# A recurrence that multiplies only the change of its state on the chain, with the old states' products added ahead

### What does this kernel compute?

```python
def step(carry, xs):
    h, c = carry
    xi_t, xf_t, xg_t, xo_t = xs
    i_t = jax.nn.sigmoid(xi_t + h @ V_i)
    f_t = jax.nn.sigmoid(xf_t + h @ V_f)
    g_t = jnp.tanh(xg_t + h @ V_c)
    o_t = jax.nn.sigmoid(xo_t + h @ V_o)
    c_new = h * c + i_t * g_t
    h_new = o_t * jnp.tanh(c_new)
    return ((h_new, c_new), h_new)
...
x = x + _L0_gnn_ref(xn, edge_index, ...) + _L0_mix_ref(xn[None], ...)[0]
x = x + _L0_ffn_ref(_layernorm(x, axis=-1)[None], U_i, V_i, b_i, ...)[0]
```

### Which lines change?

- From round 1 on, every step multiplies on the chain only the change of the state since the round before (`news`, fp16, `Vhi` alone: 12 products). The products of the old state (fp16 rows `rows_h`, one contiguous row for each step, with `Vhi` and `Vlo`: 24 products) are added into PSUM ahead, behind the preload of the next step (`preload_old`).
- The change is formed by a second scan on VectorE (`go * tc - kept`) in place of the fp16 product; one scaling by -1 of the kept row and one product that writes the new row come in, and the subtraction that made `h_lo` goes.
- Short steps are only those of round 0 (72 steps); rounds 1 to 3 are full (240 steps).
- The gate inputs are kept as two fp16 parts: ScalarE stores the first, VectorE the rest. The preload is six fp16 products with an fp16 identity, whose moving operand has a stride of 81 elements, in place of three fp32 products of a contiguous row.
- The output gate's products come behind the preload of the next step and wait for the kept row.
- Signs are turned (`V` and the states are kept negated), and the first and last eight steps of a full round stand outside of TensorE's loop. Some names of semaphores are merged ahead of the recurrence.

```diff
...
-    COARSE = 7 * UN
...
-        xg = at32[:, 0:(L + 1) * 3 * GW].rearrange("p (t n) -> p t n", t=L + 1)
+        xg = at32[:, 0:o1].bitcast(FP16).rearrange("p (q b c t) -> p q b c t", q=2, b=3 * KH, c=CH)
...
-        tc = st[:, 5 * GW:6 * GW]
-        go = st[:, 6 * GW:7 * GW]
...
-        h_hi = st[:, 12 * GW:13 * GW].bitcast(FP16).rearrange("p (b n) -> p b n", b=2)
-        h_lo = st[:, 13 * GW:14 * GW].bitcast(FP16).rearrange("p (b n) -> p b n", b=2)
+        S2 = 2 * KH * (CH + 1)
+        o2 = 23 * GW + 2 * S2
+        factors_h = st[:, 23 * GW:23 * GW + S2].rearrange("p (n o) -> p n o", o=2)
+        terms_h = st[:, 23 * GW + S2:o2].rearrange("p (n o) -> p n o", o=2)
+        news = st[:, o2:o2 + S2].bitcast(FP16).rearrange("p (b n) -> p b n", b=2)
+
+        def chunks(ap, o, shift=0):
+
+            return ap.rearrange("p (k c) o -> p k c o", k=KH)[:, :, 1 - shift:CH + 1 - shift, o]
+
+        tc, go, old_h = chunks(factors_h, 1), chunks(terms_h, 0), chunks(terms_h, 1)
+        new_h = [news[:, b].rearrange("p (n o) -> p n o", o=2) for b in range(2)]
+
+        rows_h = st[:, o2 + S2:o2 + S2 + KH * (L + 1) * (CH + 1) // 2].bitcast(FP16) \
+            .rearrange("p (k t c) -> p k t c", k=KH, t=L + 1)
...
-            steps(1, 0, COARSE, False)
-            steps(1, COARSE, L, True)
+            steps(1, 0, L, True)
...
-                    dest = xg[:, 0:L, b * CH + TC * s:b * CH + TC * s + TC].rearrange("p t c -> p c t")
-                    nc.scalar.activation(dest, ps[n % 4][:, 0:TW].rearrange("p (c t) -> p c t", c=TC),
+                    nc.scalar.activation(gate_columns(s, b, 0), ps[n % 4][:, 0:TW].rearrange("p (c t) -> p c t", c=TC),
                                          ACT.Identity, bias=gcol[:, b // KH, b % KH:b % KH + 1]) \
                         .then_inc(S["g_stored"], 1)
...
-                        nc.scalar.activation(factors[:, :, 1], ps[2 + u % 2][:, 0:GW], ACT.Tanh) \
-                            .then_inc(S["gg_done"], 1)
+                        nc.scalar.activation(factors[:, :, 1], ps[2 + u % 2][:, 0:GW], ACT.Tanh)
                         act.wait_ge(S["ci_done"], n + (u + 1))
                         nc.scalar.activation(terms[:, :, 0], ps[u % 2][:, 0:GW], ACT.Sigmoid) \
                             .then_inc(S["gi_done"], 1)
                         act.wait_ge(S["co_done"], n + (u + 1))
-                        nc.scalar.activation(go, ps[4 + u % 2][:, 0:GW], ACT.Sigmoid) \
-                            .then_inc(S["go_done"], 1)
+                        nc.scalar.activation(go, ps[4 + u % 2][:, 0:GW].rearrange("p (k c) -> p k c", k=KH),
+                                             ACT.Sigmoid)
                         act.wait_ge(S["c_done"], n + (u + 1))
-                        nc.scalar.activation(tc, cell[:, (u + 1) % 2], ACT.Tanh).then_inc(S["tc_done"], 1)
+                        nc.scalar.activation(tc, cell[:, (u + 1) % 2].rearrange("p (k c) -> p k c", k=KH), ACT.Tanh,
+                                             scale=-1.0).then_inc(S["tc_done"], 1)
...
+            def gate_rests(s):
+
+                for b in range(3 * KH):
+                    n = s * 3 * KH + b
+                    dve.wait_ge(S["g_stored"], n + 1)
+                    nc.vector.scalar_tensor_tensor(
+                        out=gate_columns(s, b, 1), in0=ps[n % 4][:, 0:TW].rearrange("p (c t) -> p c t", c=TC),
+                        scalar=gcol[:, b // KH, b % KH:b % KH + 1], in1=gate_columns(s, b, 0),
+                        op0=ALU.add, op1=ALU.subtract).then_inc(S["g_rest"], 1)
...
+                    nc.vector.tensor_scalar(Vhi, Vraw, -1.0, None, ALU.mult).then_inc(S["v_hi"], 1)
+                    nc.vector.scalar_tensor_tensor(out=Vlo, in0=Vraw, scalar=-1.0, in1=Vhi, op0=ALU.mult,
+                                                   op1=ALU.subtract).then_inc(S["v_lo"], 1)
...
+            for q in range(2):
+                nc.vector.tensor_copy(xg[:, q, :, :, L], xg[:, q, :, :, 0]).then_inc(S["g_wrap"], 1)
...
-                        old, new = u % 2, (u + 1) % 2
-                        h_old = before[:, :, :, ds(j * UN + u, 1)].rearrange("p k c t -> p k (c t)")
-                        h_new = behind[:, :, :, ds(j * UN + u, 1)].rearrange("p k c t -> p k (c t)")
-                        nc.vector.tensor_tensor(kc(terms[:, :, 1]), h_old, kc(cell[:, old]), ALU.mult) \
+                        now, new = u % 2, (u + 1) % 2
+                        h_in = before[:, :, :, ds(j * UN + u, 1)].rearrange("p k c t -> p k (c t)")
+                        h_out = behind[:, :, :, ds(j * UN + u, 1)].rearrange("p k c t -> p k (c t)")
+                        kept = rows_h[:, :, ds(j * UN + (u + 1), 1), 1:].rearrange("p k t c -> p k (t c)")
+                        dve.wait_ge(S["h_f32"], n + (u + 1))
+                        nc.vector.scalar_tensor_tensor(out=kc(terms[:, :, 1]), in0=h_in, scalar=-1.0,
+                                                       in1=kc(cell[:, now]), op0=ALU.mult, op1=ALU.mult) \
                             .then_inc(S["hc_done"], 1)
                         dve.wait_ge(S["gi_done"], n + (u + 1))
                         dve.wait_ge(S["hc_done"], n + (u + 1))
...
                                                      factors.rearrange("p n o -> p (n o)"),
                                                      terms.rearrange("p n o -> p (n o)"),
                                                      0.0, ALU.mult, ALU.add).then_inc(S["c_done"], 1)
-                        dve.wait_ge(S["tc_done"], n + (u + 1))
-
-                        nc.vector.tensor_tensor(h_hi[:, new], go, tc, ALU.mult) \
-                            .then_inc(S["hhi_done"], 1)
-                        nc.vector.tensor_tensor(h_new, kc(go), kc(tc), ALU.mult) \
-                            .then_inc(S["h_f32"], 1)
-                        dve.wait_ge(S["h_f32"], n + (u + 1))
-                        nc.vector.tensor_tensor(kc(h_lo[:, new]), h_new, kc(h_hi[:, new]), ALU.subtract) \
-                            .then_inc(S["hlo_done"], 1)
+                        if full:
+                            m = (r - 1) * L + j * UN
+                            nc.vector.tensor_scalar(old_h, kept, -1.0, None, ALU.mult).then_inc(S["old_set"], 1)
+                            dve.wait_ge(S["old_set"], m + (u + 1))
+                            dve.wait_ge(S["tc_done"], n + (u + 1))
+                            nc.vector.tensor_tensor_scan(news[:, new], factors_h.rearrange("p n o -> p (n o)"),
+                                                         terms_h.rearrange("p n o -> p (n o)"),
+                                                         0.0, ALU.mult, ALU.add).then_inc(S["new_done"], 1)
+                        else:
+                            dve.wait_ge(S["tc_done"], n + (u + 1))
+                            nc.vector.tensor_tensor(chunks(new_h[new], 1), go, tc, ALU.mult) \
+                                .then_inc(S["new_done"], 1)
+                        nc.vector.tensor_tensor(h_out, go, tc, ALU.mult).then_inc(S["h_f32"], 1)
+                        if full:
+                            dve.wait_ge(S["preloaded"], m + (u + 1))
+                        nc.vector.tensor_tensor(kept, go, tc, ALU.mult).then_inc(S["h_kept"], 1)
...
-                        pe.wait_ge(S["g_stored"], n - 3)
+                        pe.wait_ge(S["g_rest"], n - 3)
...
-                row = xg[:, ds(t, 1), :].rearrange("p t n -> p (t n)")
                 for g in range(3):
-                    nc.tensor.matmul(ps[2 * g + u % 2][:, 0:GW], ident[:, :], row[:, g * GW:(g + 1) * GW],
-                                     start=True, stop=False, skip_group_check=True)
+                    for q in range(2):
+                        part = xg[:, q, g * KH:(g + 1) * KH, :, ds(t, 1)].rearrange("p b c t -> p b (c t)")
+                        nc.tensor.matmul(ps[2 * g + u % 2][:, 0:GW].rearrange("p (b c) -> p b c", b=KH),
+                                         ident_h[:, :], part,
+                                         start=q == 0, stop=False, skip_group_check=True)
+            def preload_old(u, row, first):
+                for b in range(3 * KH):
+                    bank, o = ps[b // KH * 2 + u % 2], b % KH * CH
+                    for k in range(KH):
+                        for w in (Vhi, Vlo):
+                            ins = nc.tensor.matmul(bank[:, o:o + CH], w[:, k, col(b)],
+                                                   rows_h[:, k, ds(row, 1), first:first + CH]
+                                                   .rearrange("p t c -> p (t c)"),
+                                                   start=False, stop=False, skip_group_check=True)
+                ins.then_inc(S["preloaded"], 1)
+            def step(r, j, u, full, shift=0, wrap=False):
+                n = r * L + j * UN - SKIP
+                t = j * UN + (u + 1)
+                def add(b):
```

(146 more changed lines are left out.)

### Where does the old version spend its time?

How to read it: one execution, slowest core, us unless ns; L and a number is a source line. 1 busy time by engine, 2 the same in 40 slices (tenths; PEclk the granted TensorE clock), 3 DMA queues, 4 the chain that set the end, 5 groups by cost and what they waited for, 6 DMA issues and landing times.

```text
span 1442.1 us, 35166 instructions
## 1 busy us (share of the span) xinstructions
PE 1319.2 (91%) x13103; PEld 991.4 (69%) x13103; DVE 788.1 (55%) x2408; ACT 453.2 (31%) x1661; POOL 23.9 (2%) x40
## 2 busy tenths in 40 slices
PE   4878886699999999999899999999999999999996
PEld 2445535544434444445568999999999999999995
DVE  5567699955241333215326666666555555555555
ACT  2223426600020012000474444444333333333331
POOL 1032000000000000000000000000000000000000
PEclk9988995599999999999995555555656665565566
DMA  6000000000000000000100000000000000000002
GB/s 189 1 1 1 1 15 1 1 1 0 8 8 0 0 1 0 0 0 0 44 1 0 0 0 1 0 0 1 1 1 0 0 0 0 2 0 0 0 0 72
DMA packets 14740, 12.71 MB, mean 9 GB/s; under 512 B 2169, under 2 KB 14429, under 8 KB 14685
## 3 DMA queue, kind: packets, MB, share of 16 engines
q1 hardware_dynamic: 14684, 11.99, 2.7%
HBM read 9.43 MB, written 2.56 MB: 8 GB/s over the span
## 4 chain that ended last, share of the span: by engine, by line
PE 71%; DVE 18%; ACT 6%; issue 3%; DMA 1%; DVEq 0%; SPq 0%; ACTq 0%
PE bank L1359 19%; PE bank L1303 18%; PE bank L1371 13%; PE bank L1118 10%; DVE rz L900 5%; PE bank L1347 4%; PE bank L1323 4%; DVE Yp L1046 4%; ACT Yp L596 2%; ACT Yp L587 2%; PE bank L1203 1%; DVE AT L1054 1%; DVE Yp L1052 1%; DVE Yp L1057 1%; ACT Yp L590 1%
## 5 line engine op out<-in xcount | busy, mean ns | idle before, releaser
L1359 PE MATMUL bank<-AT,ident 128*128 (+1 forms) x1878 | 443.2, 403 | 1.2 <-DVE AT L1026 1.2
L1359 PEld LDWEIGHTS bank<-AT,ident 128*128 128x128 f32 x1878 | 393.1, 304 | 1.7 <-DVE AT L1026 1.7
L1371 PE MATMUL bank<-Yp,rz 128*128 128x32 f16 x5952 | 296.0, 189 | 22.4 <-DVE Yp L1052 15.9
L1371 PEld LDWEIGHTS bank<-Yp,rz 128*128 128x128 f16 x5952 | 280.9, 107 | 38.2 <-DVE Yp L1052 23.6
L1303 PE MATMUL bank<-AT,Yp 128*128 (+2 forms) x1200 | 258.0, 376 | 2.4 <-DVE Yp L859 2.4
L1303 PEld LDWEIGHTS bank<-AT,Yp 128*128 (+1 forms) x1200 | 117.5, 98 | 144.3 <-issue 10.5
L1046 DVE TENSOR_TENSOR_SCAN Yp<-Yp 128x128 f32<-128x128 f32 x312 | 132.6, 425 | 140.6 <-ACT Yp L590 130.9
L1371 PE MATMUL bank<-Yp,Wd 128*128 128x32 f16 x2208 | 175.5, 186 | 0.0
L587 ACT ACTIVATE Yp<-bank 128x64 f32<-128x64 f32 x312 | 71.4, 229 | 316.2 <-PE bank L1371 316.2
L1371 PEld LDWEIGHTS bank<-Yp,Wd 128*128 128x128 f16 x2208 | 150.8, 106 | 0.0
L1118 PE MATMUL bank<-Wcat,hT 128*128 128x512 f32 (+1 forms) x320 | 124.9, 546 | 3.9 <-DVE X L867 3.9
(11 more groups left out here) (191 smaller groups left out, 1077.7 us busy)
## 6 DMA issues: line engine op xcount, KB each, us to landing
out<-X SPq DMA_DIRECT2D x4, 512.0 KB
X<-in_x SPq DMA_DIRECT2D x3, 640.0 KB, 5.8
Wcat<-in_L_gnn_Wf SPq DMA_DIRECT2D x4, 256.0 KB, 4.2
AT<-in_L_mix_Wqkv SPq DMA_DIRECT2D x1, 768.0 KB, 8.6
Wcat<-in_L_gnn_W SPq DMA_DIRECT2D x3, 256.0 KB, 5.1
Wd<-in_L_gnn_W SPq DMA_DIRECT2D x3, 256.0 KB, 5.7
AT<-in_src SPq DMA_DIRECT2D x1, 640.0 KB
AT<-in_dst SPq DMA_DIRECT2D x1, 640.0 KB
```

What stands on the lines that cost most here:

```text
L1359: nc.tensor.matmul(ps[2 * g + u % 2][:, 0:GW], ident[:, :], row[:, g * GW:(g + 1) * GW], start=True, stop=False, skip_group_check=True)
L1371: ins = nc.tensor.matmul(bank[:, o:o + CH], w[:, k, col(b)], h[:, u % 2, k * CH:(k + 1) * CH], start=False, stop=last and k == KH - 1, ski ...
```

### How fast was the old version?

| | |
|---|---|
| median of 3 runs | 1442.8 us (1439.8 to 1443.43) |
| the profiled execution, its own time | 1443.77 us |
| span of the profile | 1442.1 us |
| busy share: TensorE matmul, its weight loads, VectorE, ScalarE | 91%, 69%, 55%, 31% |
| chain that ended last, by engine | TensorE 71%, VectorE 18%, ScalarE 6%, issue 3% |
| the same, by line, largest | L1359 19%, L1303 18%, L1371 13%, L1118 10% |

### What happened to the run time?

Change in run time: +2.5%.

The changed kernel took 1477.05 us (median of 4 runs, 1473.92 to 1481.23) against 1441.3 us before: ratio 1.025, 95% interval 1.0218 to 1.0282. It is slower by 2.5%, where 1372 us was forecast. The profiled execution took 1477.87 us with a span of 1476.2 us, 34.1 us more than before.

A forecast was written before the change was run, and what follows sets the result against it. The loop through three engines, no longer TensorE, was to bound the recurrence: 72 x 1.73 + 240 x 1.92 = 585 us, 589 with turns, against 659. With about 1 us more gate stage the sum was 1374; predicted 1372 us, range 1338 to 1418.

The forecast's parts named there:

- A full step before is bound by TensorE, and the change takes TensorE off that limit: Recurrence, full steps: TensorE's 0.96 + 1.36 = 2.32 us bound each; after the change it needs about 1.28 us.
- Six fp16 products of 64 columns take 0.32 us: Preload on TensorE in a full step: six fp16 products take about 0.32 us in place of 1.36.
- the stride may double the preload: Preload's strided reads may double it, delaying the output gate and the cell's tanh, about 0.2 us in each full step.
- The loop runs through the input gate, 1.73 us in a short and 1.92 us in a full step: Recurrence: the loop through three engines becomes the limit; a 0.42 us scan replaces a 0.23 us product, adding 0.19 us.
- VectorE's other additions fit in its waits: Recurrence steps: VectorE's one added scaling and one added product fit in time it spends waiting.
- The turns between the rounds cost some 4 us: Recurrence: turns between rounds add some 4 us to 585 us of steps, giving 589 against 659.
- The gate stage costs about 1 us: Gate stage ahead of the recurrence: VectorE work behind ScalarE's adds about 1 us at its end.
- One more round at the exit test: Exit test: rounding leaves states moving, so one more round of 80 steps, 154 us, gives 1528 us; slower overall 0.05.
- The exchange of 56 cheap steps for full ones: Recurrence: 128 short and 184 full steps become 72 short at 1.73 us and 240 full at 1.92 us.

### Why was the prediction wrong?

The main cause of the measured outcome is the output gate, which the change put behind the preload of the next step, together with a preload that reads with a stride. Six fp16 products of 64 columns, 162 bytes apart, take 0.71 us; in front of the output gate's products they set the step at 2.24 us. The prediction had the path wrong: it took the loop through the input gate for the longest, with 0.32 us for the preload. With the output gate's products alone moved ahead of the preload, the recurrence fell from 681.1 to 630.5 us and the kernel from 1477.05 to 1432.03 us. With the stride alone taken away the recurrence fell to 638.8 us, but the stores of the gate inputs became so slow that it began 34.6 us later, and the kernel took 1472.3 us. The second cause is VectorE's order in the gate stage: with two tiles normalized ahead, and nothing else altered, the kernel fell to 1465.1 us. With the output gate's products and the normalizations both moved, it took 1414.69 us, 0.9811 of the kernel before (interval 0.9794 to 0.9827).

Point by point:

- *A full step before is bound by TensorE, and the change takes TensorE off that limit.* Right: full steps went from 2.29 to 2.24 us on average, and TensorE then waits in each (busy share 83% after 91%). But 0.05 us a step is all that was gained, since another chain stood just behind.
- *Six fp16 products of 64 columns take 0.32 us.* This step failed, and it decided the result. It carried the rate of contiguous products (27 ns for 32 columns) over to a strided operand, and measured were 0.71 us, at granted clock 1.00 (2.4 GHz) and 0.50 (1.2 GHz) alike. With a contiguous row they took 0.29 us where addresses are fixed, so the rate itself was right; in the loop, where an address is computed for each product, they took 0.56 us even so, and the output gate still ended last there. That the stride may double the preload, and so delay the output gate, stood in the prediction as something that could eat the gain, at 0.2 us in each full step. The mechanism and its price were right (2.24 against 2.01 us, 0.23), but the sum left it out, and it acted in short steps too (1.97 against 1.75 us). The Trainium skill bears on it (Advanced Engine Details and Errata, SBUF Cachelines): accesses that each go to a different 16-byte line of SBUF pay a penalty. The trace agrees, with 0.71 us for elements 162 bytes apart against 0.29 us for contiguous ones.
- *The loop runs through the input gate, 1.73 us in a short and 1.92 us in a full step.* For the short step the length is right: 1.74 to 1.75 us once the output gate is out of the way. For the full step the length is 2.01 us, because the new scan costs more than the 0.19 us by which its duration exceeds the product's: from the start of the cell's tanh to the scan's start it is 0.35 us, where it was 0.28 to 0.30 to the product's. 0.09 us in 240 steps are 22 us of the miss. In the changed kernel neither length ruled, since the output gate ended last: 1.97 and 2.24 us.
- *VectorE's other additions fit in its waits.* Right in the changed kernel, whose chain doesn't run through them. With the output gate's products moved ahead of the preload, the kept row does hold the longer full steps, at 2.07 to 2.12 us.
- *The turns between the rounds cost some 4 us.* The turns of the loops inside a round were put at nothing: each eighth step is longer by 0.3 us among the short steps, which the undisturbed step that was read didn't contain. With the output gate's products moved ahead, this and the loop through the kept row keep the mean of the full steps at 2.09 us.
- *The gate stage costs about 1 us.* It cost 13.2: the prediction counted only VectorE's work at the stage's end and not that the rests stand in VectorE's order ahead of the normalizations that TensorE's transposes wait for (the wait of its weight loads there rose from 7.1 to 22.0 us).
- *One more round at the exit test.* It didn't come: 312 steps before and after.

The sum of the outcome, from the traces: the 184 steps that were full before gain 184 x 0.05 = 9 us; the 56 steps that were short and became full lose 56 x (2.24 - 1.86) = 21; the 72 short ones lose 72 x (1.99 - 1.86) = 9; that is 21 of the 22.3 us by which the recurrence grew, and 13.2 come from the gate stage. Against the sum of 1374 us that was forecast, 240 full steps are longer by 0.32 us (77 us, of which 22 are the longer loop through the input gate and 55 the output gate behind the preload), 72 short ones by 0.26 (19 us), and the gate stage by 12; less the 4 us for the turns between the rounds, which these means contain, that is 104 us, and 103 were missed. The exchange of 56 cheap steps for full ones was counted in the prediction, but with a full step at 1.92 us it would have cost next to nothing.

What stays open: with the output gate ahead of the preload full steps are 2.09 us in the mean and not 2.01. Read from the step lengths, the steps at the turns make about 0.055 us of that and the longer steps ahead of them, where the kept row's loop holds, about 0.026; no run separates the two, and why a turn costs more there (some 0.46 us) than in short steps (0.3) isn't shown. No kernel was tried with a contiguous preload and cheap stores, that is, with both layouts at once.

### What carries over to other kernels?

When work is taken off the limiting engine, list every chain that stands just below the old limit, with the order of issue on each engine, before the gain is counted: here the next one was 0.05 us a step away (2.24 against 2.29). Work that is "prepared for the next step" belongs behind the last product that this step waits for; moving it there gave 45 us here. A layout decides on two sides: the one that made the stores cheap made the reads dear, and the reverse gave 42.3 us in the recurrence and cost 34.6 ahead of it; and work added to an in-order engine delays what is queued behind it, even when the engine has time to spare.

### What did the runs show of the hardware?

- A matmul's moving operand of 64 fp16 elements that are 162 bytes apart took 118 ns (0.71 us for six), of contiguous ones 48 ns (0.29 for six). With the stride it was the same at granted clock 1.00 and 0.50. The products of the state's change, whose elements are 4 bytes apart, went on at about 30 ns for 32 columns (eight in 0.24 us).
- Inside a loop, contiguous products whose address is computed for each took 93 ns (0.56 us for six) in place of 48; the trace has one 46 ns register instruction for each. That these make the difference is argued, not shown apart.
- Stores of 2-byte elements 384 bytes apart took 1.94 us on ScalarE and 1.76 on VectorE for 128x320, contiguous ones 0.53 and 0.55; in the kernel before, ScalarE's 4-byte stores 768 bytes apart took 0.81.
- The short step in which the engines' loops turn, each eighth, took 0.3 us more than the others: 2.27 against 1.97 us, and 2.05 against 1.75 with the output gate's products ahead of the preload.
